# Gated linear attention: key-value products and pair sums kept in PSUM, all pair sums on VectorE

## The diff under test

The product becomes two instructions of 512 elements: the even one goes from PSUM to SBUF (`kv_even`), the odd one is written back into its own PSUM bank. The sum adds the even product into that bank, on VectorE for all units. The scan reads the bank. GpSimd no longer has any sum. Since the bank is in use until the scan has read it, TensorE's values of unit n + 2 wait for the scan of unit n, where they waited for its product. The products wait for the sum of two units ago, where they waited for the scan.

```diff
-            DVE_ORDER += [("product", n + 1, 0)] + ([("sum", n + 1, 0)] if (n + 1) % 2 == 0 else [])
+            DVE_ORDER += [("product", n + 1, 0)] + [("sum", n + 1, 0)]
         DVE_ORDER += [("scan", n, 0)] + BETWEEN_DVE.get(n, [])
...
-        POOL_ORDER += ([("sum", n + 1, 0)] if n + 1 < NU and (n + 1) % 2 == 1 else []) + [("q_state", n, 0)] + BETWEEN_POOL.get(n, [])
+        POOL_ORDER += [("q_state", n, 0)] + BETWEEN_POOL.get(n, [])
...
-        kv = sb("kv", [P, 2, 2, HALF])
+        kv_even = sb("kv_even", [P, 2, HALF])
...
                 elif what == "values":
-                    pe.wait_ge(by_dve, DVE_AT["product", g - 2, 0] if g >= 2 else DVE_AT["ownv%d" % (KT - 1), 2 * (B - 1), 0])
+                    pe.wait_ge(by_dve, DVE_AT["scan", g - 2, 0] if g >= 2 else
+                               DVE_AT["ownv%d" % (KT - 1), 2 * (B - 1), 0] if g == 1 else DVE_AT["lowv%d" % (KT - 1), 2 * B - 1, 0])
...
-                        pe.wait_ge(by_dve, DVE_AT["product", NU - 1, 0])
+                        pe.wait_ge(by_dve, DVE_AT["scan", NU - 1, 0])
...
-                elif what == "sum":
-                    pool.wait_ge(by_dve, DVE_AT["product", g, 0])
-                    done = nc.gpsimd.tensor_tensor(kv[:, g % 2, 0, :], kv[:, g % 2, 0, :], kv[:, g % 2, 1, :], ALU.add)
...
                     if g >= 2:
-                        dve.wait_ge(by_dve, DVE_AT["scan", g - 2, 0])
-                    done = nc.vector.tensor_tensor(kv[:, g % 2, :, :], ring[:, 2 * (g % 2):2 * (g % 2) + 2, :], kT[:, unit(g)[0], :, :], ALU.mult)
+                        dve.wait_ge(by_dve, DVE_AT["sum", g - 2, 0])
+                    b, even, odd = unit(g)[0], ring[:, 2 * (g % 2), :], ring[:, 2 * (g % 2) + 1, :]
+                    nc.vector.tensor_tensor(kv_even[:, g % 2, :], even, kT[:, b, 0, :], ALU.mult)
+                    done = nc.vector.tensor_tensor(odd, odd, kT[:, b, 1, :], ALU.mult)
                 elif what == "sum":
                     dve.wait_ge(by_dve, DVE_AT["product", g, 0])
-                    done = nc.vector.tensor_tensor(kv[:, g % 2, 0, :], kv[:, g % 2, 0, :], kv[:, g % 2, 1, :], ALU.add)
+                    odd = ring[:, 2 * (g % 2) + 1, :]
+                    done = nc.vector.tensor_tensor(odd, odd, kv_even[:, g % 2, :], ALU.add)
                 elif what == "scan":
-                    if g % 2 == 0:
-                        dve.wait_ge(by_dve, DVE_AT["sum", g, 0])
-                    else:
-                        dve.wait_ge(by_pool, POOL_AT["sum", g, 0])
+                    dve.wait_ge(by_dve, DVE_AT["sum", g, 0])
...
-                    done = nc.vector.tensor_tensor_scan(state[:, g % 2, 1:1 + HALF], decay_pair[:, unit(g)[0], :], kv[:, g % 2, 0, :], 0.0,
+                    done = nc.vector.tensor_tensor_scan(state[:, g % 2, 1:1 + HALF], decay_pair[:, unit(g)[0], :], ring[:, 2 * (g % 2) + 1, :], 0.0,
                                                         ALU.mult, ALU.add)
```

## The program it belongs to

```python
q, k, kg = heads(x @ Wq), heads(x @ Wk * SCALE), heads(x @ Wg1 @ Wg2)
v = heads(x @ Wv)
gate = silu(x @ Wg + bg)
g = exp(log_sigmoid(kg) / 16)
# for every token t, in order, per batch and head:
state = state * g[t][:, None] + k[t][:, None] * v[t][None, :]      # 8 x 16
o[t] = q[t] @ state
o = (o - mean(o)) * rsqrt(var(o) + eps)
return (gate * o) @ Wo
```

## Baseline

| | before |
|---|---|
| time, median of 3 | 1646.35 us (1641.93 to 1648.42) |
| time of the profiled execution | 1641.23 us |
| its span | 1639.5 us |
| busy: TensorE | 1395.2 us (85%) |
| busy: VectorE | 1022.1 us (62%) |
| busy: GpSimd | 731.3 us (45%) |
| busy: ScalarE | 621.8 us (38%) |
| q_state, line 2161, GpSimd | 32 of 2324 ns, 74.4 us |
| scan, line 2289, VectorE | 32 of 1747 ns, 55.9 us |
| product, line 2276, VectorE | 32 of 1221 ns, 39.1 us |
| sum, line 2153, GpSimd | 16 of 2141 ns, 34.3 us |
| sum, line 2279, VectorE | 16 of 1952 ns, 31.2 us |

### Its profile

One profiled execution on the slowest core, in us unless ns is written; L12 is line 12 of the kernel. 1 busy time (PEld: TensorE's weight loads), 2 busy tenths in 40 slices (PEclk: granted clock), 3 DMA queues, 4 the chain that ended last, 5 costly groups with the idle time before them and its releaser, 6 DMA issues. The chain is left out here.

```text
span 1639.5 us, 22737 instructions
## 1 busy us (share of the span) xinstructions
PE 1395.2 (85%) x7067; PEld 881.4 (54%) x7067; DVE 1022.1 (62%) x2060; ACT 621.8 (38%) x1164; POOL 731.3 (45%) x1011
## 2 busy tenths in 40 slices
PE   7999999999999978899988988888668999459950
PEld 3555555555555558444547963334334554359950
DVE  4666555656555446746659638999666576536646
ACT  2544444444444432243336535111232333047630
POOL 3777777777777841410002012778450003310026
PEclk9999999999999989999999998998889999679985
DMA  3231211222211331742000010000054210154414
GB/s 95 64 104 44 55 41 45 61 49 47 50 45 40 98 109 49 102 117 41 4 1 1 1 36 0 0 1 1 0 121 59 41 22 33 55 181 151 142 62 125
DMA packets 73616, 93.96 MB, mean 57 GB/s; under 512 B 15025, under 2 KB 50882, under 8 KB 73154
## 3 DMA queue, kind: packets, MB, share of 16 engines
q1 hardware_dynamic: 70034, 84.30, 21.2%
q0 software_dynamic: 3072, 8.39, 1.6%
q10 hardware_dynamic: 432, 0.26, 0.1%
HBM read 46.00 MB, written 16.91 MB: 38 GB/s over the span
## 5 line engine op out<-in xcount | busy, mean ns | idle before, releaser
L727 ACT ACTIVATE x_tok<-mla_banks 128x512 f32<-128x512 f32 (+3 forms) x384 | 168.5, 489 | 297.6 <-PE mla_banks L620 293.8
L502 POOL TENSOR_TENSOR mla_sums_by_key<-mla_sums_by_key,x_tok 128x512 f32<-128x512 f32 (+3 forms) x256 | 225.5, 903 | 25.2 <-POOL x_tok L479 11.8
L800 DVE TENSOR_REDUCE mla_part_max<-mla_banks 128x1 f32<-128x512 f32 (+3 forms) x256 | 132.6, 580 | 59.8 <-PE mla_banks L562 33.9
L636 PE MATMUL mla_banks<-x_tok,mla_v_tok 128*64 128x512 f32 (+3 forms) x768 | 145.7, 500 | 24.2 <-POOL x_tok L479 23.2
L176 POOL TENSOR_TENSOR ln_rstd<-ln_var_eps,minus_half 128x4 f32<-128x4 f32 x24 | 27.5, 1157 | 307.4 <-DVE ln_var_eps L168 307.2
L1418 ACT ACTIVATE x_scratch<-x_banks 128x512 f32<-128x512 f32 x160 | 90.9, 599 | 150.2 <-PE x_banks L1344 110.7
L619 PE MATMUL mla_banks<-mla_q_split,mla_k_high 128*128 128x512 f32 (+3 forms) x384 | 147.0, 391 | 0.9 <-DMA mla_q_and_shift<-mla_shift_rows 0.6
L620 PE MATMUL mla_banks<-mla_q_and_shift,mla_k_low_and_one 128*128 128x512 f32 (+3 forms) x384 | 130.0, 347 | 0.0
L1490 DVE TENSOR_REDUCE x_neg_max<-x_banks 128x2 f32<-128x308 f32 x256 | 106.6, 473 | 27.9 <-PE x_banks L1294 26.7
L562 PE MATMUL mla_banks<-mla_k_high,mla_q_split 128*128 128x512 f32 (+3 forms) x384 | 117.2, 386 | 1.4 <-DVE mla_q_split L786 0.5
L619 PEld LDWEIGHTS mla_banks<-mla_q_split,mla_k_high 128*128 128x128 f32 x384 | 72.4, 189 | 64.7 <-issue 55.8
(11 more groups left out here) (334 smaller groups left out, 3490.4 us busy)
## 6 DMA issues: line engine op xcount, KB each, us to landing
mla_k_high<-mla_k_high SPq DMA_DIRECT2D x64, 128.0 KB, 2.3
mla_q_and_shift<-mla_q_split SPq DMA_DIRECT2D x64, 128.0 KB, 2.3
mla_inv_sum<-mla_inverse_sums SPq DMA_DIRECT2D x32, 256.0 KB, 3.9
x_q_stack<-x_chan_high SPq DMA_DIRECT2D x64, 128.0 KB
moe_w<-in_moe_w SPq DMA_DIRECT2D x16, 512.0 KB, 4.5
rows_by_expert<-zeros SPq DMA_DIRECT2D x10, 512.0 KB, 4.1
moe_x_expert<-rows_by_expert SPq DMA_DIRECT2D x8, 640.0 KB, 5.6
results_by_expert<-moe_y_expert SPq DMA_DIRECT2D x8, 640.0 KB, 3.7
```

The source lines that it names most:

```text
L502: nc.gpsimd.tensor_tensor(so_far, before, pT[:, slot + h, 0:n], ALU.add).then_inc(add_done, 1)
L636: done = nc.tensor.matmul(outp[HEAD[h], BANK - n:], v[:, half * SEQ_TILES + j, h, :], pT[:, slot + h, 0:n], start=(j == 0), stop=(j == QT ...
L727: nc.scalar.activation(pT[:, c % PR, 0:n], ring_t[:, c % TR, 0:n], ACT.Exp).then_inc(exp_done, 1)
L800: nc.vector.tensor_reduce(dst, side_bank(at)[:, 0:size], AX, ALU.max, negate=True).then_inc(n_free, 1)
```

## Expected

VectorE was taken to pace the units: 3.2 us of work plus a 1.2 us wait, 4.4 against 4.21, about +6 us in 32 units; late values +3, hidden work -3. Sum +6: 1652 us, 1642 to 1663 in 8 of 10 cases.

## Timing with the edit

Run time went down by 0.52%.

The kernel after takes 1634.12 us (1633.29 to 1636.59), beside 1644.69 us for the kernel before in the same comparison: a ratio of 0.9948, 95% interval 0.9928 to 0.9967. A second comparison gave 1635.25 us beside 1640.86, a ratio of 0.9959 (0.9943 to 0.9975). The change makes the kernel faster by about half a per cent.

What follows compares the result with a forecast made beforehand.

Steps and rivals of the forecast that it cites:

- the operands in PSUM end the stretching: VectorE's sum and scan: losing their second SBUF operand, both should run at their shortest, 693 and 1210 ns.
- VectorE needs 3.2 us per unit: VectorE per unit: three 512-element operations of 692 ns and a scan of 1.21, some 3.2 us with small overlaps.
- the longer wait stands between two neighbours on VectorE: Values n + 2 start only after scan n, so the formerly hidden TensorE transfer falls between scan n and product n + 2.
- the size of that gap: VectorE's wait for TensorE per unit: 1.07 us for weight load and two matmuls, about 0.1 for signals, taken as 1.2.
- the prediction's sum: All 32 units: 4.4 us each against 4.21 adds about 6; late values add 3, hidden work takes off 3: +6 us.
- the side: Whole kernel, faster or slower: chances 0.10 faster by over 0.5%, 0.54 within 0.5%, 0.36 slower.
- every unit was priced like a plain pair: All 32 units were priced from one pair of 8.42 us, 4.21 per unit, becoming 4.4 each.
- the prediction's way to the other side: Units: other steps' work, about 12 us, hides wholly in the gap and instructions overlap more: 4.0 us per unit, 1637 us.
- values starting late behind gates, about 3 us: Units where TensorE also has a gate or mean after the outputs: values start some 0.2 us late, about 3 us in all.
- other work hides in the gap, 3 us: VectorE's new gap in the units: work of other steps falls into it and hides some 3 us.

## Afterwards

### Why the prediction was wrong

It forecast 1652 us (1642 to 1663), 6 us slower than before; the kernel became about half a per cent faster, 1634.12 us beside 1644.69.

**The main cause of the measured outcome.** Before, VectorE's operations with two SBUF operands (sum and scan) and GpSimd's operations ran one after the other. In a plain pair of units, two q_states (GpSimd's products of states and queries), two scans and both sums follow each other, and the steps between their ends add up to 8.41 of its 8.42 us. The change takes scans and sums out of these turns: VectorE then needs 3.15 us for a unit and waits 0.83 us for TensorE's next values, 3.98 us against 4.21. The traces show where the 4.9 us at the last scan come from:

| stretch | before, us | after, us | gain, us |
|---|---|---|---|
| start of the first product (in the span) | 1018.34 | 1017.15 | 1.19 |
| units 0 to 3 (clock partly low) | 13.33 | 17.85 | -4.52 |
| units 4 to 19 | 67.63 | 65.95 | 1.68 |
| units 20 and 21 | 7.52 | 8.14 | -0.62 |
| units 22 to 25 (GpSimd's gating) | 23.93 | 16.30 | 7.63 |
| unit 26 to the end of the last scan | 32.66 | 33.11 | -0.45 |

So the largest gain lies where GpSimd had most to do: its two gating products, recorded with 2.80 and 3.27 us, stood in the same turns before, and two scans were recorded with 3.37 and 3.34 us; after, all scans took 1.21 us. No run has the gating alone, but with all sums on VectorE and the scans' operands left in SBUF two scans there still took 3.37 us each. The 16 units in the middle gained less than 16 times 0.23 us, because VectorE waited longer for TensorE in two places (1.69 us at the end of a round, and 1.14 us in front of the first centring).

Taking GpSimd's sums out of the turns brings as much by itself: with all sums on VectorE but operands of sum and scan left in SBUF, a unit took 4.04 us and the kernel 1635.24. That the two totals are alike comes from different parts: that kernel lost nothing in units 0 to 3 (13.13 us) and gained only 1.7 us in units 22 to 25 (22.25 us). The PSUM operands bring more, but the longer wait takes it back: with the sum written to SBUF, so that values wait for the sum and not the scan, the kernel took 1621.92 us.

**Right: the operands in PSUM end the stretching, and VectorE needs 3.2 us per unit.** It was 3.15, and the longest scan 1212 ns, against 3368 before.

**Right: the longer wait stands between two neighbours on VectorE.** Put alone into the kernel before, it made it 11 us slower (1654.75 beside 1643.41).

**Wrong, and decisive: the size of that gap.** The prediction took 1.07 us for weight load and two matmuls from a stretch where they stood in TensorE's queue behind other matmuls, and with 0.1 for signals came to 1.2. There the row of the values begins at 1054.42, while the gate's matmuls in front of it run until 1055.01:

```profile
1053.05 1.96 PE L2087 MATMUL gla_side<-x_chan,gla_w_g 128*128 128x512 f32 x4
```

So part of the 1.07 us was waiting. When the values started at once, the same pair took 0.74 us, and VectorE's gap was 0.83, 0.09 of it signals. The 0.37 us too much are 12 us in the 32 units of the prediction's sum, and some 8 us in the 22 units in which VectorE did wait for TensorE in front of its product (22 times 0.37, an estimate). With 0.83 the same sum gives 3.15 + 0.83 = 3.98 us per unit, 32 x 0.23 = 7.4 us less, and about 1639 us from the 1646.35 of before: the side would have been right. The Trainium skill, "TensorE: Matmul & The Clock Gate", section "Single matmul latency", gives (398 + N) / 2.4 ns for one bf16 matmul at the fast clock, an estimate of 379 ns for N = 512. The shortest values matmul in the trace of the kernel after, of another type, was 388 ns, close to it.

**Wrong: every unit was priced like a plain pair.** What the change would save where GpSimd has work beside the units stood in the sum at nothing. In units 22 to 25 it was 7.6 us, where four times 0.23 would be 0.9. That the corrected sum comes to 1639 us, near the measured time, is therefore in part luck: the plain units gained less than it says, the gating more, and the start lost 4.5 us. The same holds for the prediction's way to the other side, 4.0 us per unit and 1637 us: the plain unit took 3.98, but because TensorE's part was shorter, not because other work hid in the gap.

**Wrong: values starting late behind gates, about 3 us, and nothing for the clock.** Units with a gate on TensorE show the same gap of 0.83 us as those without; the weight loads still waited 0.60 us for the scan there. What the prediction lacked was the clock at the start. From 1015 to 1036 us the granted clock averaged 0.67 of full speed, and from 1020 to 1030 it was 0.50, the 1.2 GHz level. TensorE had sat idle for 3.57 us, worked for 0.74 us from 1017.29, and then sat idle for 4.24 us; the same pair of matmuls then took 1.22 us. TensorE and then VectorE of the kernel after there, from their timelines:

```profile
1022.27 1.22 PE L2071 MATMUL gla_ring<-gla_v_split,gla_spread 128*128 128x512 f32 x2 [4.24 <-DVE gla_state L2287]
...
1023.53 0.69 DVE L2275 TENSOR_TENSOR gla_kv_even<-gla_ring,gla_k_chan 128x512 f32<-128x512 f32 x1 [1.31 <-PE gla_ring L2071]
...
1035.00 0.69 DVE L2275 TENSOR_TENSOR gla_kv_even<-gla_ring,gla_k_chan 128x512 f32<-128x512 f32 x1 [3.86 <-PE gla_ring L2071]
```

Against 0.83 each, two gaps of 1.31 and the one of 3.86 cost 4.0 us. In the longest of them the values stood behind outputs at the slow clock and a gate. The kernel before had the same 0.67 in this stretch, but there values waited only for a product, not for a scan, and behind the first product VectorE waited 0.73 us for TensorE, once.

**Too small: other work hides in the gap, 3 us.** From the third product on, VectorE does not wait for TensorE in front of 8 of 30 products, those that stand behind work of other steps. In front of two of these works it waited 1.14 and 1.15 us instead, so six gaps were hidden, some 5 us (6 times 0.83, an estimate).

### What to carry to other kernels

Before an engine is called full, look at where its instructions end: if ends on VectorE and GpSimd follow each other like beads while their records overlap, the two take turns, and what an operation holds up is the step between two ends, not the length of its record: GpSimd's sum of 2.19 us held up 1.07, and moving it to VectorE, where it held up 0.55, made the pair 0.35 us shorter. Price a change in the units where an engine has extra work, too, and not in the plain ones alone. A wait that is newly put between neighbours should be priced from a place where the other engine was idle, not from its full queue. And when an in-place result keeps a buffer busy longer, ask which single operand must stay there: writing the sum elsewhere freed the bank a scan earlier and was worth some 12 us here.

### What the runs showed of the hardware that was not expected

GpSimd's sum of 512 elements, recorded with 2.19 us, ended only 1.07 us after the scan before it had; the rest of its record is read as its own waiting. VectorE's sum of as many elements took 0.55 us in its turn.

The longer wait alone cost nothing in a plain pair of the kernel before (8.42 us with and without it), although VectorE's idle time in front of products rose from 3.0 to 34.9 us: idle time and standing still inside an instruction replaced each other.

VectorE operations that read and write the same PSUM bank took 0.69 to 0.70 us for 512 elements, and a scan 1.21 us with its second operand in PSUM as in SBUF.
